# Token order for one batch's head inputs: SBUF transfers and 32x32 vector transposes in place of TensorE transposes

**Profiler page.** One profiled execution on the slowest core, in us unless ns is written; L12 is line 12 of the kernel. 1 busy time (PEld: TensorE's weight loads), 2 busy tenths in 40 slices (PEclk: granted clock), 3 DMA queues, 4 the chain that ended last, 5 costly groups with the idle time before them and its releaser, 6 DMA issues. The chain is left out here.

```text
span 1602.5 us, 28361 instructions
## 1 busy us (share of the span) xinstructions
PE 1581.2 (99%) x10364; PEld 1339.7 (84%) x10364; DVE 1164.3 (73%) x1991; ACT 1195.3 (75%) x2300; POOL 823.7 (51%) x506
## 2 busy tenths in 40 slices
PE   8999999999999999999999999999998999999999
PEld 7788888888888888888888888888886788888887
DVE  6877667676776767667676766767677888888874
ACT  4575688888888888888888888888888544454441
POOL 2253377676767767676776767677677000000000
PEclk9999999999999999999999999999999999999999
DMA  3022345455464554546455454545546843344411
GB/s 128 27 92 67 120 158 188 175 162 201 150 205 153 186 176 166 197 153 200 155 184 179 161 202 152 204 152 183 180 158 232 303 157 118 128 153 158 158 53 53
DMA packets 125913, 253.40 MB, mean 158 GB/s; under 512 B 8784, under 2 KB 44752, under 8 KB 123600
## 3 DMA queue, kind: packets, MB, share of 16 engines
q1 hardware_dynamic: 125776, 251.59, 46.6%
HBM read 212.76 MB, written 38.80 MB: 157 GB/s over the span
## 5 line engine op out<-in xcount | busy, mean ns | idle before, releaser
L60 PE MATMUL bank<-x_hi,w_hi 128*128 128x512 f32 x1152 | 462.4, 401 | 0.0
L62 PE MATMUL bank<-x_hi,w_lo 128*128 128x512 f32 x1152 | 449.8, 390 | 0.0
L61 PE MATMUL bank<-x_lo,w_hi 128*128 128x512 f32 x1152 | 448.8, 390 | 0.0
L263 DVE SCALAR_TENSOR_TENSOR hs<-bank,par,hs 128x511 f32<-128x511 f32 (+2 forms) x384 | 287.1, 748 | 176.3 <-ACT hs L255 167.2
L889 ACT ACTIVATE em<-rows,cs_tok 128x128 f32<-128x128 f32 x1024 | 311.9, 388 | 3.3 <-DMA rows<-cs_rows 3.3
L1039 POOL TENSOR_TENSOR cg<-grow,c_ch 128x768 f32<-128x768 f32 x128 | 295.2, 2325 | 3.6 <-DMA grow<-cs_grow 3.6
L158 POOL TENSOR_TENSOR w_lo<-w_raw,w_hi 128x1024 fp32r<-128x1024 f32 x73 | 224.2, 3072 | 105.3 <-ACT w_hi L154 105.2
L62 PEld LDWEIGHTS bank<-x_hi,w_lo 128*128 128x128 f32 x1152 | 216.5, 188 | 46.4
L61 PEld LDWEIGHTS bank<-x_lo,w_hi 128*128 128x128 f32 x1152 | 217.2, 189 | 40.8 <-issue 0.5
L60 PEld LDWEIGHTS bank<-x_hi,w_hi 128*128 128x128 f32 x1152 | 217.1, 188 | 40.4 <-issue 0.5
L1030 POOL TENSOR_TENSOR xw<-xd,to_end 128x384 f32<-128x384 f32 x128 | 103.9, 832 | 258.3 <-DVE xd L957 258.3
(11 more groups left out here) (177 smaller groups left out, 2637.7 us busy)
## 6 DMA issues: line engine op xcount, KB each, us to landing
rows<-cs_rows SPq DMA_DIRECT2D x128, 512.0 KB, 5.3
grow<-cs_grow SPq DMA_DIRECT2D x128, 384.0 KB, 7.1
w_raw<-w_pairs SPq DMA_DIRECT2D x73, 512.0 KB, 4.9
gated<-yg SPq DMA_DIRECT2D x128, 256.0 KB, 6.2
g_raw<-gated SPq DMA_DIRECT2D x15, 2048.0 KB, 8.1
cb<-w_out SPq DMA_DIRECT2D x16, 1024.0 KB, 5.0
x_plus_ffn<-m_sb SPq DMA_DIRECT2D x8, 256.0 KB, 2.0
acc<-x_plus_ffn SPq DMA_DIRECT2D x1, 2048.0 KB, 10.5
```

The lines of the kernel that those rows point to most:

```text
L60: pe.matmul(out, a_hi, b_hi, start=first, stop=False)
L61: pe.matmul(out, a_hi, b_lo, start=False, stop=False)
L62: return pe.matmul(out, a_lo, b_hi, start=False, stop=last)
L263: dve.scalar_tensor_tensor(dst[:, back:], bank[:, 0:SEQ - back], now[:, TAPS - 1 - back:TAPS - back], dst[:, back:], ALU.mult, ALU.add).th ...
```

**Starting point.**

| what | value |
|---|---|
| median of 3 runs | 1605.83 us (1604.47 to 1606.0) |
| the profiled execution | 1604.24 us, span 1602.5 us |
| PE busy | 1581.2 us (99%) |
| DVE, ACT, POOL busy | 1164.3, 1195.3, 823.7 us |
| DMA | 253.40 MB, mean 158 GB/s |
| skip L989 on DVE | x128, mean 747 ns |
| mix L966 on DVE | x128, mean 1464 ns |
| gating L1047 on POOL | x128, mean 1310 ns |
| decay L1030 on POOL | x128, mean 832 ns |

**Computes.**

```python
hBC = silu(conv4(hBC) + conv_b)
hs, Bx, Cx = split(hBC)
X = (hs * dt[..., None]).reshape(b, nchunk, CH, H, P)
M = einsum('bclhn,bcshn->bclsh', Cc, Bc) * exp(segsum(A_dt))
Y_diag = einsum('bclsh,bcshp->bclhp', M, X)
states = einsum('bclhn,bclhp->bchpn', B_decay, X)      # then carried from chunk to chunk
Y_off = einsum('bclhn,bchpn->bclhp', Cc, prev_states) * exp(A_cs)[..., None]
y = Y_diag + Y_off + D[None, None, :, None] * hs
xg = y * silu(gate)                                     # then group RMS norm and out_proj
```

**Change tried.** Batch 0's `hs` is no longer turned by TensorE. The SiLU writes it with its four 32-token squares of every chunk apart (`by_square`), four transfers within SBUF bring each 32-token square's columns onto 32 partitions (`hs_rows`), and one VectorE transpose of 32x32 blocks writes it in token order into `xd`, which is then scaled in place. The convolution of batch 0 works in a buffer of its own (`hs_pre`), the outputs of batch 0 land in PSUM in the same permuted order, and the gating puts them back, writing over `gate`, from where they are stored. GpSimd's order changes as well: gating comes ahead of the decays, the second `scale_c` waits for the first mix, and `split_lo` for the second.

```diff
 def silu_hs(act, t, par_t, b):
+    if b: (as before)
+    else:
+        after(act, "skip_added", u - 4)
+        act.activation(by_square(hs[:, par_t, b]), in_order(hs_pre[:]), ACT.Silu).then_inc(s["hs_ready"], 1)
...
-    y_bank = [bank[:, 4 + b].rearrange("p (c l) -> p c l", l=CH) for b in range(BATCH)]
+    y_bank = [by_square(bank[:, 4]), bank[:, 5].rearrange("p (c l) -> p c l", l=CH)]
...
+    def spread(t):                                   # SyncE
+        after(sp, "hs_ready", 2 * t)
+        if t:
+            sp.wait_ge(hs0_turned, t)
+        for j in range(SQS):
+            sp.dma_start(hs_rows[bass.ts(j, SQ)], hs[:, t % 2, 0, bass.ts(j, NC * SQ)]).then_inc(hs_spread, 16)
...
             for b in range(BATCH):
                 growth(n, b)
+            spread(n)
         if n + 2 <= TILES:
             load_pair(sp, G + n + 2)
...
-    for b in range(BATCH):                           # TensorE
-        turn_hs(n, b)
+    turn_hs(n, 1)
...
+    def square_hs(t):                                # VectorE, between skip and scale_hs
+        dve.wait_ge(hs_spread, (t + 1) * SQS * 16)
+        after(dve, "y_full", u - 2)
+        after(dve, "xw_ready", u - 2)
+        dve.transpose(xd[:, 0].rearrange("p c (q i) -> p i c q", q=SQ),
+                      hs_rows[:].rearrange("p i (c s) -> p i c s", s=SQ)).then_inc(hs0_turned, 1)
...
     for n in range(1, TILES + 1):                    # GpSimd
-        for b in range(BATCH):
-            decay(n - 1, b)
         if n >= 2:
             for b in range(BATCH):
                 gating(n - 2, b)
         for b in range(BATCH):
+            decay(n - 1, b)
+        for b in range(BATCH):
+            if b:
+                after(pool, "m_ready", 2 * (n - 1))
             scale_c(n - 1, b)
+        after(pool, "m_ready", 2 * (n - 1) + 1)
         if n < TILES:
             split_lo(pool, n + 1 + G, (n + 1) % 2)
```

More of the change, by code:

```diff
@@ L55 @@
 SQ = 32
+SQS = CH // SQ
 def mm3(pe, out, a_hi, a_lo, b_hi, b_lo, first, last):
@@ L197, in layer_kernel @@
             hs = sb("hs", [P, 2, BATCH, SEQ])
-            gate = sb("gate", [P, 2, BATCH, SEQ])
+            hs_pre = sb("hs_pre", [P, SEQ])
+            hs_rows = sb("hs_rows", [P, P // SQ, NC * SQ])
             two = ExitStack()
@@ L236, in layer_kernel @@
             hs_bank, gate_bank = bank[:, 0:2], bank[:, 2:4]
-            names = ("tap0", "taps", "hs_ready", "gate_ready", "filled", "hs_turned", "xd_ready", "xw_ready",
+            names = ("tap0", "taps", "hs_ready", "gate_ready", "filled", "xd_ready", "xw_ready",
                      "drops0", "drops1", "exp_done", "m_ready", "states_full", "prev0", "prev_steps", "grown", "y_full",
@@ L265, in taps_rest, with hs_raw @@
                                              ALU.mult, ALU.add).then_inc(taps, 1)
+            in_order = lambda a: a.rearrange("p (c j s) -> p c j s", j=SQS, s=SQ)
+            by_square = lambda a: a.rearrange("p (j c s) -> p c j s", j=SQS, s=SQ)
+            by_block = lambda a: a.rearrange("p (j x) -> p j x", j=SQS)
+            def hs_raw(par_t, b):
+                return hs[:, par_t, b] if b else hs_pre[:]
             def conv(dve, t, q, b):
@@ L270, in conv @@
                 dve.wait_ge(s["tap0"], at("tap0", u))
-                taps_rest(dve, hs[:, q % 2, b], hs_bank[:, b], par_of(t), s["taps"], at("taps", u - 1))
+                taps_rest(dve, hs_raw(q % 2, b), hs_bank[:, b], par_of(t), s["taps"], at("taps", u - 1))
             def silu_hs(act, t, par_t, b):
@@ L275, in silu_hs @@
                 act.wait_ge(s["taps"], at("taps", u))
-                act.activation(hs[:, par_t, b], hs[:, par_t, b], ACT.Silu).then_inc(s["hs_ready"], 1)
+                if b:
+                    act.activation(hs[:, par_t, b], hs[:, par_t, b], ACT.Silu).then_inc(s["hs_ready"], 1)
+                else:
+                    after(act, "skip_added", u - 4)
+                    act.activation(by_square(hs[:, par_t, b]), in_order(hs_pre[:]), ACT.Silu).then_inc(s["hs_ready"], 1)
             fill_bank = [bank[:, f] for f in range(4)]
@@ L497, in _ @@
                     act.wait_ge(s["filled"], at("filled", b))
-                    tap_first(act, hs[:, 0, b], hs_bank[:, b], par_of(0), s["tap0"])
+                    tap_first(act, hs_raw(0, b), hs_bank[:, b], par_of(0), s["tap0"])
                 keep_b(G - 1)
@@ L738, in layer_kernel @@
                 sb, _ = alloc(three)
+                gate = sb("gate", [P, 2, BATCH, SEQ])
                 xd = sb("xd", [P, BATCH, NC, P])
@@ L747, in layer_kernel @@
                 grow_loaded = [sem(f"grow_loaded{b}") for b in range(BATCH)]
-                y_bank = [bank[:, 4 + b].rearrange("p (c l) -> p c l", l=CH) for b in range(BATCH)]
+                y_bank = [by_square(bank[:, 4]), bank[:, 5].rearrange("p (c l) -> p c l", l=CH)]
+                hs_spread, hs0_turned, hs1_turned = sem("hs_spread"), sem("hs0_turned"), sem("hs1_turned")
                 turn_bank = [bank[:, 6 + b].rearrange("p (c l) -> p c l", l=CH) for b in range(BATCH)]
@@ L787, in store @@
                         sp.wait_ge(s["gated"], at("gated", t * 2 + b))
-                        sp.dma_start(gated_dram[t, :, bass.ts(b, SEQ)], yg[:, b]).then_inc(gated_stored[b], 16)
+                        sp.dma_start(gated_dram[t, :, bass.ts(b, SEQ)], yg[:, b] if b else gate[:, t % 2, b]).then_inc(gated_stored[b], 16)
+                    def spread(t):
[4 more added lines that the diff above has]
+                            sp.dma_start(hs_rows[bass.ts(j, SQ)], hs[:, t % 2, 0, bass.ts(j, NC * SQ)]).then_inc(hs_spread, 16)
+                    spread(0)
                     for b in range(BATCH):
@@ L835, in turn_hs @@
                             last = pe.transpose(turn_bank[b][:, c], hs[:, t % 2, b, bass.ts(c, CH)], ident[:])
-                        last.then_inc(s["hs_turned"], 1)
+                        last.then_inc(hs1_turned, 1)
                     def states(t, b):
@@ L841, in states @@
                         after(pe, "xw_ready", u)
+                        if b == 0:
+                            after(pe, "prev_steps", u - 2)
                         for c in range(NC - 1):
@@ L861, in outputs @@
                         last.then_inc(s["y_full"], 1)
-                    for b in range(BATCH):
-                        turn_hs(0, b)
+                    turn_hs(0, 1)
                     for n in range(1, TILES + 1):
@@ L905, in tap_next @@
                         after(act, "filled", u)
-                        after(act, "skip_added", u - 4)
-                        tap_first(act, hs[:, t % 2, b], hs_bank[:, b], par_of(t), s["tap0"])
+                        if b:
+                            after(act, "skip_added", u - 4)
+                        else:
+                            after(act, "hs_ready", u - 2)
+                        tap_first(act, hs_raw(t % 2, b), hs_bank[:, b], par_of(t), s["tap0"])
                     def silu_gate(t, b):
@@ L911, in silu_gate @@
                         act.wait_ge(gate_filled, u + 1)
-                        after(act, "gated", u - 4)
+                        if b:
+                            after(act, "gated", u - 4)
+                        elif t >= 2:
+                            act.wait_ge(gated_stored[b], (t - 1) * 16)
                         act.activation(gate[:, t % 2, b], gate_bank[:, b], ACT.Silu).then_inc(s["gate_ready"], 1)
@@ L951, in _ @@
                 def _(dve):
+                    def square_hs(t):
+                        u = t * 2
+                        dve.wait_ge(hs_spread, (t + 1) * SQS * 16)
[3 more added lines that the diff above has]
+                                      hs_rows[:].rearrange("p i (c s) -> p i c s", s=SQ)).then_inc(hs0_turned, 1)
                     def scale_hs(t, b):
                         u = t * 2 + b
[L954 to L957, removed]
+                        if b == 0:
+                            dve.wait_ge(hs0_turned, t + 1)
+                        else:
+                            dve.wait_ge(hs1_turned, t + 1)
+                            after(dve, "y_full", u - 2)
+                            after(dve, "xw_ready", u - 2)
+                        dve.tensor_tensor(by_head(xd[:, b]), by_head(turn_bank[b] if b else xd[:, b]),
                                           head(dt[:, NC * b:NC * (b + 1)], t).to_broadcast([P, NC, 2, HD]),
@@ L986, in skip @@
                         after(dve, "y_full", u)
-                        if t:
+                        if b == 0:
+                            after(dve, "gated", u - 2)
+                        elif t:
                             dve.wait_ge(gated_stored[b], t * 16)
-                        dve.scalar_tensor_tensor(yg[:, b], hs[:, t % 2, b],
+                        flat = (lambda a: a) if b else by_block
+                        dve.scalar_tensor_tensor(flat(yg[:, b]), flat(hs[:, t % 2, b]),
                                                  par[:, t, W_D:W_D + 1],
```

(11 more changed lines are left out.)

**Effect.** The kernel needs nearly the same time, 0.48% more.

The changed kernel takes 1612.66 us (median of 5 runs, 1612.15 to 1618.39) against 1605.83 us: a ratio of 1.0048, with a 95% interval of 1.0033 to 1.0063. It is slower by about 7 us, where 1580 us had been forecast. It is the slowest of the five (1618.39 us), so its losses are larger than those behind the median.

A forecast was written before the change was run, and what follows sets the result against it. The prediction took TensorE, busy 99% of the span, to bound the kernel. Four transposes saved at about 0.43 us a tile over 64 tiles give 27 us, 1605.8 - 27 = 1579; it predicted 1580 us, range 1568 to 1606.

The forecast's parts named there:

- TensorE sets the time, and four transposes are worth 0.43 us a step: TensorE, busy 99% of the span: batch 0's four transposes gone, about 0.43 us a tile, 27 us over 64 tiles.
- The transfers land about 6.0 us after the SiLU's end: SiLU done at 905.48; the four transfers, 256 KB queued behind some 400 GB/s, land near 911.5.
- The vector transpose takes 0.71 us: VectorE, free at 909.99, has an extra transpose of about 0.71 us ahead of two scalings of 1.28 us together.
- From the landing to the end of both decays takes 3.0 us: VectorE and GpSimd: transfers land near 911.5, and the decays then end near 914.5.
- the case without a late landing: VectorE and GpSimd: xd ready at 912.0, decays of 1.62 us end at about 913.6, leaving 1.6 us of room.
- the one with it: Transfers land near 911.5, 1.5 us after VectorE asks; decays end near 914.5, still ahead of the states.
- The decays end ahead of the states with 0.7 us to spare: GpSimd's decays end near 914.5, ahead of TensorE's states, which start at about 915.2 with four transposes gone.
- GpSimd's new order may let the mixes run faster: Waits before GpSimd's later work delay the weights' split about 1 us, some 2 us of room; mixes may speed up.
- The way to the other side: Transfers land near 914, decays end at 917, TensorE waits about 1.5 us a tile: about 1670 us; slower has chance 0.16.

**Why the prediction was wrong.**

The main cause of the outcome is the late landing of the four transfers within SBUF. They land about 7.1 us after the SiLU that feeds them (median), since they queue behind bulk loads, the last of which are two growth loads (decay factors for GpSimd) of 384 KB each, and the transpose, the scaling, the decay and so TensorE's states wait for them: 50 of the 60 steps in the middle came out longer than the 16.07 us that they could take. With the vector transpose reading what needed no transfer, and all operations and transfers kept, the kernel took 1579.39 us; with the transfers issued ahead of the growth loads they landed 4.2 us after the SiLU and it took 1584.64 us; as written it takes 1612.66.

- **TensorE sets the time, and four transposes are worth 0.43 us a step.** Right. Undisturbed steps fell from 16.50 to 16.06 us, and the forecast total of 1579 us is what the kernel without the wait measured.
- **The transfers land about 6.0 us after the SiLU's end.** This step failed. The forecast saw that the engines are at some 400 GB/s at that time, but put a single guess for the delay. From the end of the SiLU to the transpose it measured 5.9 to 9.2 us, 7.1 in the median, and TensorE has to wait once that is more than 6.85, unless the step before was late already: it was more in 37 of 60 steps, and TensorE stood still in 27. The issue of four separate transfers takes 2.54 us of it, which the sum did not have as a term, and the median from issue to landing is 4.8 us, against 2.6 with the growth loads behind.
- **The vector transpose takes 0.71 us.** Undersized. It was taken from another transpose of the same shape; this one, with strided operands, takes 1.10 us. The kernel without the wait has it too, so it does not hold TensorE by itself, but it uses up 0.39 us of the room for the landing.
- **From the landing to the end of both decays takes 3.0 us.** Right by luck: the states started 2.84 us after the landing. The transpose is longer than forecast, but the first states need only the first of the two decays, which ends 0.8 us before the second. (The forecast's two sums also differ: the case without a late landing puts both scalings ahead of the decays, the one with it only the first. It changes neither the forecast time nor the range.)
- **The decays end ahead of the states with 0.7 us to spare.** This followed from the landing, and it failed with it. The forecast judged the slack at one point and with one value; the landing varies by 3.3 us from step to step, and every excess is lost for good, as TensorE's next work starts later by it. Steps 1 to 60 average 16.563 us against 16.500 before: the waits cost 0.50 us a step, a little more than the 0.43 that had been won.
- **The edges were not in the sum.** The first step lengthens from 16.50 to 19.90 us. The first transfers go out ahead of the first loads, which land 2.4 us later; that this is the reason is not shown, but it is not the wait for the landing, as the kernel without that wait has 21.10 us there. Near the end large loads of the next stage delay the transfers so far that VectorE waits 7.39 us, and one step takes 21.41 us.
- **GpSimd's new order may let the mixes run faster.** Not so in the changed kernel: a mix took 1559 ns on average, against 1464 before, since the late landing moves GpSimd's first `scale_c` onto the first mix (in the step looked at the mix began before it ended, and took 1.83 us); with the wait for the landing gone a mix took 1238 ns. What became faster is GpSimd's own work: `scale_c` takes 1842 ns against 2325. And the worth of the order was far undersized. On the old kernel the order alone is worth 0.2% (1603.45 against 1606.8 us), but within the change the old order costs 75 us (1688.13 us), and leaving out only GpSimd's two waits for the mixes costs 44 us (1656.45 us).
- **The way to the other side.** It named the right mechanism, a late landing, but with a wait of 1.5 us a tile (1670 us) where 0.50 us a step was lost on average. The real case lay between it and the forecast, and outside the range.

The Trainium skill states under "DMA: Bandwidth & Descriptors", section "Issuing engines are not separate DMA queues", that transfers run on the same 16 DMA engines and interleave there, whichever engine started them. The traces agree that the transfers are slowed by others: with 768 KB moved from ahead of them to behind them, their way from issue to landing fell from 4.8 to 2.6 us. Issuing them from another engine was not tried.

**What to carry to other kernels.**

When work leaves the bottleneck engine by way of a transfer, add up the whole chain from the bottleneck back to itself, over as many steps as it spans, with the transfer's own issue time and the bytes ahead of it in the same issue order, and compare it with the new, shorter time of as many steps; in the step looked at it was 32.94 us for two steps against 32.13. What is left over is the room for the landing, and the spread of the landing counts as much as its mean. A transfer on that chain belongs ahead of bulk loads that have slack: moving one line took this kernel from 1612.66 to 1584.64 us. Where VectorE gains work, long GpSimd operations that read SBUF have to be kept off its operations with two SBUF inputs: two waits that do so were worth 44 us here.

**What the runs showed of the hardware.**

- A VectorE operation with two SBUF inputs and a GpSimd operation do not share the time, the later one waits. The mix of 128x1024 takes 1.22 us alone; begun 0.03 us behind GpSimd's split of the weights (`w_lo`) of 2.40 us it took 3.46 us, and the GpSimd operation lost nothing. Where the mix began first, `w_lo` took 3.16 us in place of 2.40 (kernel before). The Trainium skill says so under "SBUF — State Buffer", section "SBUF: two separate sides": the shared port pair is an exclusive lock, and the one that starts first holds it for its whole instruction. The traces agree with that order.
- One kernel can change its rhythm in the middle of an execution. With GpSimd's old order and the transfers first, four executions took from 1615 to 1663 us at the same granted clock (0.995 to 0.996); the one profiled, the slowest, ran at 16.1 to 16.6 us in steps 1 to 9 and at 17.5 from step 10 on. What tips it over was not looked into, and the other three have no trace.
- A 32x32-block vector transpose of 128x512 took 0.71 us with the whole tile in order and 1.10 us with the rearranged views of this change. Which of the two views, read or written, costs it was not separated.
